# Earlier row sums between tiles, other banks for one unit's queries and keys, and one product on another engine, in a four-stage transformer kernel

## What was changed

It has four parts.

1. **Start and stage 1.** PE's first wait is for the projection's weights alone (semaphore `w1_q`); it waits for the other two weights at the first use of them. SP loads tiles 1 to 3 of X, and then tiles 4 to 7 one behind each of the first four carries; the mask goes behind them.
2. **Attention's entry, in both layers.** Unit (0, 1) puts its queries and keys in banks 4 and 5 in place of 0 and 1. So its projection does not wait for unit (0, 0)'s banks; that of unit (0, 2) waits for unit (0, 0) alone, and the first scores wait for unit (0, 1)'s L1226. On POOL the inverse roots of units (0, 0) and (0, 1) stand ahead of these units' additions.
3. **Network.** The half of `hs` that is not shifted is not copied any more; `norm3` reads it from F1. SP issues one DMA less for each tile, DVE's L1262 becomes eight instructions of 128 columns in place of four of 256, and inside the loop the address of F1 takes further register instructions.
4. **Stage 4, last group.** The key product of pair 5 goes from DVE to POOL.

```diff
-RING_D = (("q", 2, 0), ("q", 4, 0), ("q", 5, 0), ("q", 6, 0), ("q", 7, 0), ("q", 0, -1))
+RING_D = (("q", 2, 0), ("q", 4, 0), ("q", 6, 0), ("q", 7, 0), ("q", 0, -1))
-LAST_D = (0, 2, 4, 5, 6, 7)
+LAST_D = (0, 2, 4, 6, 7)
+def qk_bank(t, s):
+    return 4 if isinstance(t, int) and (t, s) == (0, 1) else 0
...
-            for dst, src in ((s1_wqkv, io["s1_wqkv"]), (s1_wug, io["s1_wug"]), (s1_wo, io["s1_wo"])):
+            sp.dma_start(s1_wqkv, io["s1_wqkv"]).then_inc(w1_q, 16)
+            for dst, src in ((s1_wug, io["s1_wug"]), (s1_wo, io["s1_wo"])):
                 sp.dma_start(dst, src).then_inc(w1_in, 16)
...
-                sp.dma_start(hs[:, :, 0:P], F1[:, t, :, 0:P]).then_inc(s3_in, 16)
...
             for s in range(B):
                 carry(0, s)
+                tile_in(T - B + s)
+            sp.dma_start(mask, io["mask"]).then_inc(c_rot, 16)
...
-            pe.wait_ge(w1_in, 48)
+            pe.wait_ge(w1_q, 16)
...
-                    if not first:
+                    if isinstance(t, int) and n == (0, 2):
+                        pe.wait_ge(s2_rot, ordinal(0, 0, done=1) + L)
+                    elif not (isinstance(t, int) and n in ((0, 0), (0, 1))):
                         pe.wait_ge(s2_rot, ordinal(*n) + L)
-                    project(bank[0], 0, s2_q)
+                    project(bank[qk_bank(t, s)], 0, s2_q)
...
                 if valid(*m):
+                    if isinstance(t, int) and n == (0, 2):
+                        pe.wait_ge(s2_rot, ordinal(0, 1, done=1) + L)
                     scores(m, 0)
...
+            def shifted(t, s, k):
+                return hs[:, s, P:D] if k else F1[:, t, s, 0:P]
...
-                    i = dve.tensor_scalar(s3_hn[:, s], hs[:, s], mv3[:, s, 0:1], rs3[:, s, 1:2], ALU.subtract, ALU.mult)
+                    for k in range(2):
+                        i = dve.tensor_scalar(s3_hn[:, s, k * P:(k + 1) * P], shifted(t, s, k), mv3[:, s, 0:1],
+                                              rs3[:, s, 1:2], ALU.subtract, ALU.mult)
...
                 if valid(*d):
                     a, b = d
+                    if not early(d):
+                        inverse_norms(a, b)
...
                 if valid(*n):
+                    if early(n):
+                        inverse_norms(t, s)
                     pool.wait_ge(s2_rot, ordinal(t, s, done=1) + L)
...
-                if n < GROUPS - 1:
-                    keys(n, 5)
+                keys(n, 5)
                 products(n, 3)
```

More of the change, by code:

```diff
@@ L324, in _, with tile_in @@
                 sp.dma_start(dst[:], src).then_inc(c_in, 16)
-            for dst, src in ((s1_wqkv, io["s1_wqkv"]), (s1_wug, io["s1_wug"]), (s1_wo, io["s1_wo"])):
+            sp.dma_start(s1_wqkv, io["s1_wqkv"]).then_inc(w1_q, 16)
+            for dst, src in ((s1_wug, io["s1_wug"]), (s1_wo, io["s1_wo"])):
                 sp.dma_start(dst, src).then_inc(w1_in, 16)
-            for t in range(1, T):
+            def tile_in(t):
                 sp.wait_ge(x_in, 16 * t)
                 sp.dma_start(X[:, t], xt[:, t]).then_inc(x_in, 16)
-            sp.dma_start(mask, io["mask"]).then_inc(c_rot, 16)
+            for t in range(1, T - B):
+                tile_in(t)
             def attention_weights(l):
@@ L486, in s1 @@
                     wait(pe, s1_sg_ok, ordinal(*y, 1, done=1))
+                    if isinstance(t, int) and y == (0, 0):
+                        pe.wait_ge(w1_in, 32)
                     for k in range(KD):
@@ L921, in s2 @@
                         act.wait_ge(s2_add, ordinal(*n) + L)
-                    act.activation(sq[:, 0:INNER], bank[0], ACT.Square)
-                    act.activation(sq[:, INNER:2 * INNER], bank[1], ACT.Square).then_inc(s2_sq, 1)
+                    act.activation(sq[:, 0:INNER], bank[qk_bank(t, s)], ACT.Square)
+                    act.activation(sq[:, INNER:2 * INNER], bank[qk_bank(t, s) + 1], ACT.Square).then_inc(s2_sq, 1)
                 if valid(*m):
@@ L1213, in s2 @@
                     dve.tensor_tensor(qkA[:, s % 2].rearrange("p (j h d) -> p j h d", j=2, d=DH),
-                                      banks[:, 0:2].rearrange("p j (h d) -> p j h d", d=DH),
+                                      banks[:, qk_bank(t, s):qk_bank(t, s) + 2].rearrange("p j (h d) -> p j h d", d=DH),
                                       rotA[:, t].unsqueeze(2).broadcast_to([P, 2, HEADS, DH]), ALU.mult)
@@ L1221, in s2 @@
                     dve.wait_ge(s2_ss, ordinal(t, s, done=1) + L)
-                    src = banks[:, 0:2].rearrange("p j (h two d) -> p j h two d", two=2, d=DH // 2)
+                    src = banks[:, qk_bank(t, s):qk_bank(t, s) + 2].rearrange("p j (h two d) -> p j h two d", two=2, d=DH // 2)
                     dst = qkB.rearrange("p (j h two d) -> p j h two d", j=2, two=2, d=DH // 2)
@@ L1245, in s2 @@
                     inverse(3)
+            def shifted(t, s, k):
+                return hs[:, s, P:D] if k else F1[:, t, s, 0:P]
             def norm3(l, t):
-                dve.wait_ge(s3_in, (t + l * T) * 96 + 96)
+                dve.wait_ge(s3_in, (t + l * T) * 80 + 80)
                 for s in range(B):
                     for k in range(2):
-                        i = dve.bn_stats(st3[:, s, 6 * k:6 * k + 6], hs[:, s, k * P:(k + 1) * P])
+                        i = dve.bn_stats(st3[:, s, 6 * k:6 * k + 6], shifted(t, s, k))
                 i.then_inc(s3_st, 1)
@@ L1680, in s2, with early @@
                     pool.tensor_tensor(hrn[:, b % 2], hrn[:, b % 2], mhalf[:], ALU.pow).then_inc(s2_rn, 1)
+                def early(u):
+                    return isinstance(u[0], int) and u in ((0, 0), (0, 1))
+                if valid(*d):
+                    a, b = d
+                    if not early(d):
+                        inverse_norms(a, b)
                     pool.wait_ge(s2_rn, ordinal(a, b, per=2, done=2) + 2 * L)
```

7 lines of the change are left out of this document (3 added, 4 removed).

## The program it belongs to

```
x = x + L0_attn(layernorm(x))     # a running sum of exp(k) and exp(k)*v over the sequence
x = x + L0_ffn(layernorm(x))      # two layers of: local attention, then a gated network
x = x + L1_attn(layernorm(x))     # attention among 16 pieces of each token
x = x + L1_ffn(layernorm(x))      # network on values and weights quantised to FP4 in blocks of 16

# L0_attn: q, k, v = rms(x) @ w;  y = sigmoid(rms(q)) * cumsum(exp(rms(k))*v) / cumsum(exp(rms(k)))
# L0_ffn, for each of two layers:
h = shift_token(x)      # columns 0:128 as they are, columns 128:256 from the row before
q, k, v = heads(h @ wqkv);  q, k = rotary(l2norm(q)*qs, l2norm(k)*ks)
x = x + softmax_over_two_windows_of_128(q @ k.T) @ v @ wo
h = normalise(shift_token(x)) * lg + lb
x = x + (a * gelu(g)) @ w2      # a, g = split(h @ w1)
# L1_attn: scores of 16 pieces against 16 pieces, softmax, values, w_out
```

## Baseline

| | |
|---|---|
| median of 3 runs | 2444.8 us (2443.41 to 2445.68) |
| the profiled execution | 2442.69 us, its span 2440.7 us |
| PE | 2313.9 us busy, 95% of the span |
| DVE | 1717.7 us, 70% |
| POOL | 1573.4 us, 64% |
| ACT | 1032.4 us, 42% |
| chain that ended last | PE 37%, issue 25%, POOL 21%, DVE 12%, DMA 2% |
| 16 DMA engines | 6.1% of their span, 47.04 MB |

### One profiled run, no edit

One profiled execution on the slowest core, in us unless ns is written; L12 is line 12 of the kernel. 1 busy time (PEld: TensorE's weight loads), 2 busy tenths in 40 slices (PEclk: granted clock), 3 DMA queues, 4 the chain that ended last, 5 costly groups with the idle time before them and its releaser, 6 DMA issues.

```text
span 2440.7 us, 36368 instructions
## 1 busy us (share of the span) xinstructions
PE 2313.9 (95%) x10980; PEld 1466.0 (60%) x10980; DVE 1717.7 (70%) x3195; ACT 1032.4 (42%) x2703; POOL 1573.4 (64%) x1349
## 2 busy tenths in 40 slices
PE   7999899999988999899999988999999999689998
PEld 3555466666665555466666665555655555356665
DVE  4888577777753332477777763664599999978886
ACT  5665466666651111466666651111422332222332
POOL 4775787887850112588788761222599999657774
PEclk9999899999999999899999999999999999889999
DMA  4100000000002110100000001010000000000000
GB/s 156 39 0 9 13 10 9 9 10 9 2 14 78 30 30 20 51 11 10 9 9 10 2 10 47 27 30 22 1 1 1 1 1 38 1 1 18 17 17 18
DMA packets 54923, 47.95 MB, mean 20 GB/s; under 512 B 7600, under 2 KB 52288, under 8 KB 54080
## 3 DMA queue, kind: packets, MB, share of 16 engines
q1 hardware_dynamic: 54848, 47.04, 6.1%
HBM read 23.64 MB, written 6.55 MB: 12 GB/s over the span
## 4 chain that ended last, share of the span: by engine, by line
PE 37%; issue 25%; POOL 21%; DVE 12%; DMA 2%; SPq 1%; ACT 1%; POOLq 1%; DVEq 0%; ACTq 0%
PE bank L607 11%; PE bank L617 7%; POOL arena L1672 5%; POOL arena L1690 4%; POOL arena L1684 4%; PE bank L681 4%; DVE arena L1412 3%; POOL arena L1816 3%; PE bank L456 3%; PE bank L537 2%; PE bank L488 2%; PE bank L666 1%; POOL arena L1819 1%; DMA X<-in_x 1%; PE bank L708 1%
## 5 line engine op out<-in xcount | busy, mean ns | idle before, releaser
L537 PE MATMUL bank<-arena 128*128 128x512 f32 x768 | 371.1, 608 | 9.2 <-DVE arena L1226 8.3
L1672 POOL TENSOR_TENSOR arena<-arena 128x512 f32<-128x512 f32 x256 | 266.2, 1040 | 169.4 <-DVE arena L1200 169.4
L607 PE MATMUL bank<-arena 128*128 128x512 f32 (+1 forms) x704 | 317.1, 595 | 1.0 <-DVE F L1238 1.0
L898 ACT ACTIVATE arena<-arena 128x256 f32<-128x256 f32 x512 | 256.0, 502 | 71.2 <-DVE arena L1195 69.0
L961 ACT ACTIVATE arena<-bank,arena 128x512 f32<-128x512 f32 x96 | 65.9, 686 | 412.0 <-PE bank L607 412.0
L607 PEld LDWEIGHTS bank<-arena 128*128 128x128 f32 (+1 forms) x704 | 131.6, 189 | 141.1 <-issue 135.4
L1333 DVE SCALAR_TENSOR_TENSOR arena<-bank,arena 128x512 f32<-128x512 f32 x96 | 71.5, 747 | 201.3 <-ACT arena L961 201.3
L537 PEld LDWEIGHTS bank<-arena 128*128 128x128 f32 x768 | 139.4, 195 | 115.7 <-issue 110.1
L1189 DVE TENSOR_TENSOR arena<-bank,arena 128x512 f32<-128x512 f32 x256 | 174.9, 683 | 46.1 <-PE bank L507 46.1
L1773 POOL TENSOR_TENSOR arena<-arena,F 128x2048 f32<-128x2048 f32 x47 | 191.4, 4085 | 18.6 <-ACT arena L1008 9.5
L1205 DVE COPY arena<-bank 128x512 f32<-128x512 f32 x128 | 88.4, 691 | 160.7 <-PE bank L517 160.7
(11 more groups left out here) (182 smaller groups left out, 4985.9 us busy)
## 6 DMA issues: line engine op xcount, KB each, us to landing
X<-in_x SPq DMA_DIRECT2D x8, 512.0 KB, 3.8
arena<-F SPq DMA_DIRECT2D x64, 64.0 KB
arena<-F SPq DMA_DIRECT2D x16, 256.0 KB
out<-X SPq DMA_DIRECT2D x8, 512.0 KB, 2.9
arena<-F SPq DMA_DIRECT2D x64, 63.5 KB
arena<-F SPq DMA_DIRECT2D x16, 254.0 KB
arena<-in_wqkv SPq DMA_DIRECT2D x2, 1536.0 KB, 6.7
arena<-in_w SPq DMA_DIRECT2D x2, 1386.0 KB, 6.6
```

What stands on the lines that cost most here:

```text
L537: mm = pe.matmul(dst, s2_hT[:, k], wqkv[:, k, lo:lo + 512], start=k == 0, stop=k == KD - 1)
L607: mm = pe.matmul(bank[b + 2 * (j % 2)][0:n, :], w1[:, k, c:c + n], s3_hT[:, k], start=k == 0, stop=k == KD - 1)
L898: i = act.activation(pr[:, p, h], pr[:, p, h], ACT.Exp, bias=nmx[:, p, h:h + 1], accum_out=sm[:, p, h:h + 1])
L1672: pool.tensor_tensor(pr[:, p], pr[:, p], rsm[:, p].unsqueeze(2).broadcast_to([P, 2, 2 * P]), ALU.mult).then_inc(s2_nm, 1)
```

## A guess before measuring

PE was taken to bound most of the span, with gains only in its holes: start and stage 1 -4.9, attention's entries -9.6, network -0.2, stage 4 -1.9, sum -16.6 us, so 2428 us, range 2422 to 2436 us.

## Timing with the edit

Faster: a run takes 0.52% less time than it did.

The kernel after takes 2432.66 us (median of 5 runs, 2431.03 to 2433.86), the kernel before 2445.68 us in the same comparison: 13.0 us between these medians, and by the ratio of 0.9948 12.7 us, with an interval of 0.9937 to 0.9959, so 10 to 15 us faster. The forecast was faster, 2428 us, within 2422 to 2436. Direction and range held. But the sum was -16.6 us, and the two profiled executions lie 11.8 us apart (spans 2440.7 and 2428.9 us). That is nearer to the first rival (-11 us, 2434 us), to which the prediction gave 20%, than to the forecast.

A forecast was written before the change was run, and what follows sets the result against it.

The forecast's parts named there:

- the first rival: Attention entries and stage 1: holes close, but half clock and a carry queued behind weights leave about -11 us, 2434 us; 20%.

## Review

### What to carry to other kernels

Before pricing an instruction that is pulled ahead, ask when its result is first asked for (here 0.24 us were to be won) and who stands behind the one it is put before (here PE, by way of two engines). Count every hole of PE that a change makes longer with the half clock that may follow it: here 0.5 us more of hole at unit 2 was followed by some 1.7 us of half clock in layer 1 (6.10 us from the start of its projection to the start of its last piece, for 4.42 in layer 2), and by none in layer 2, where PE waited 1.04 us for ACT instead. And where an issue is seen stuck for 13 us behind one copy, look at that copy's shape before its bytes: 127 rows as 112 and 15 was worth more than the whole change. The shape alone doesn't make an issue stick: the attention copies 127 rows too, with a quarter of the bytes, and the issue behind such a copy took 0.55 to 0.89 us in the rows read.

### What the runs showed of the hardware

- Holes alike by 0.1 us had either clock behind them. In the drain the hole was 1.32 to 1.34 us in all twelve kernels that don't fill it, and the sum behind it took from 1.12 to 2.08 us (1.13 in before, 2.00 in after). 1.89 us ahead of the second scores was followed by 1.13 and by 2.08. In the rows read, every hole that was filled had full clock behind it. What decides between the two at a given hole these runs don't settle.
- Eight DVE instructions of 128x128 that subtract and multiply by a number per row start 0.256 us apart; four of 128x256 take 1.30 us in all. Statistics over 128 columns start 0.195 us apart.
- With every cure that was tried together, the banks, the roots in their old place, 112 and 15 rows and the extra matmuls, the kernel takes 2402.58 us (ratio 0.9831, 0.9817 to 0.9844), against 2443.89 us before: 41 us, of which the change itself had 12.7.
